# Float attention of three-layer cross attention: key-major scores instead of transposed probabilities

### What does this kernel compute?

```python
q = (layer_norm(x, gq, bq) @ Wq)          # 16 heads of 8 channels
k, v = split(layer_norm(ctx, gkv, bkv) @ Wkv)
attn = softmax(einsum('bhid,bhjd->bhij', q, k) * SCALE)   # 128 x 77 for each head
out = einsum('bhij,bhjd->bhid', attn, v) @ Wproj + bproj
x = x + out
x = x + gelu(layer_norm(x, gm, bm) @ W1 + b1) @ W2 + b2
```

### What does the change do?

Float units no longer compute probabilities with queries on the partitions and transpose them. The 77 keys are laid out in three blocks of 26 (the last two overlap by one key), so that four heads of 26 keys fill 104 partitions. The scores are computed twice: with queries on the partitions, for the maxima alone, and with keys on the partitions. Before exp the maxima are added to the second by a product with bfloat16 parts of the maxima, which TensorE has transposed. The first scores of the next unit are issued between the transposed scores of a unit (`SST`). Values and sums of exp come from products into four groups of 32 output partitions, one for each four heads, and the division follows on the 128 x 128 output. The values are computed for each block with the keys repeated for four heads and masked (`vrep`, `vmask`). Score banks are three pairs now for float units, the third being the banks of the transposes. All five orders are written anew; the first of TensorE had 7, 5, 3 and 3 `keep` in its first stages and has 1 of another form (`keep 1 3`, two products) there.

```diff
-TENSOR_ORDER = """keep 0 0 0 0 0 0 0
-T a1.0
...
+TENSOR_ORDER = """T a1.0
+proj a1.0
+keep 1 3
+val a1.0
+S 0 1
+T a1.2
+proj a1.2
+fold 0 1
+S 2
...
 pv 15
-keep 32
-proj a3.0
+keep 1
 projout 7
-S 16
-T a3.1
-S 17
 proj a3.1
-keep 32 32 32 32
+nmT 16 17
+ST 16 17
 T f1.2
-keep 32 32 32 32 32 32 32
-hidden f1.2.0 f1.2.1 f1.2.2 f1.2.3
-pT 32
-ffout f1.2.0
-pT 33
+keep 0 0
+hidden f1.2.0 f1.2.1
+pvF 8
+hidden f1.2.2
 S 18
-ffout f1.2.1 f1.2.2 f1.2.3
-S 19
-pT 34 35
-pv 16 17
+hidden f1.2.3
+ffout f1.2.0 f1.2.1 f1.2.2 f1.2.3
+nmT 18
+SST 18
+keep 4
+projF 8
 T a3.2
-projout 8
-keep 36
+nmT 19
+keep 4
 proj a3.2
-keep 36 36
-S 20
-pT 36
-S 21
-pT 37
-S 22
-pT 38
-pv 18
-pT 39
-S 23
-keep 40 40
-pT 40
-pv 19
-pT 41
-projout 9
-keep 42 42 42
-pT 42
-keep 43
-pv 20
-pT 43 44 45
-pv 21
-pT 46
+SST 19
+nmT 20
...
+        self.width = self.keys if self.quantised else len(STARTS) * SPAN
+        self.slot = k % 2 if self.quantised else k % SLOTS
...
-        kbd = [sb("k_by_head%d" % n, [P, B, QH, KEYS[n]], F32 if n == 2 else BF16) for n in range(LAYERS)]
+        kbd = [sb("k_by_head%d" % n, [P, B, QH, KEYS[n]], BF16) for n in range(2)]
+        kblk = sb("k_by_block", [P, B, len(STARTS), QH, SPAN])
+        hT4 = sb("normedT_by_block", [P, B, len(STARTS), QH, SPAN])
...
+        vsel = sb("v_by_quad", [ROWS4, B, QH, len(STARTS), QH * DH])
+        ones = sb("ones_by_quad", [ROWS4, len(STARTS), QH, DH])
...
-        ET = sb("expT", [M, 2, HU * P])
+        ET = sb("expT", [ROWS4, ERING, 2, len(STARTS) * P])
+        rs3 = sb("inv_sums3", [P, P])
...
-        S = ctx.enter_context(nc.psum_tensor("scores_or_hidden", [P, 4, 512], F32))
-
-        pT = ctx.enter_context(nc.psum_tensor("probsT", [P, HU * P], F32))
+        S = ctx.enter_context(nc.psum_tensor("scores_or_hidden", [P, 2 * SLOTS, 512], F32))
+        pT = S[:, 4:6, :].rearrange("p b c -> p (b c)")
+
...
+            def masked_values(job, m):
+
+                dve.wait_ge(s_vp3, m + 1)
+                dve.wait_ge(s_mask, 2)
+                dve.tensor_tensor(vsel[:, :, :, m, :].rearrange("j b q (h d) -> j (b q) h d", d=DH),
+                                  pre[0:ROWS4, 0:B * D].rearrange("j (q h d) -> j q h d", h=QH, d=DH),
+                                  vmask[:, m, :].unsqueeze(1).unsqueeze(3).to_broadcast([ROWS4, B * QH, QH, DH]),
+                                  ALU.mult).then_inc(s_vf, 1)
+
...
+                if u.quantised:
+                    by_head, axes = both.rearrange("p b (h j) -> p b h j", h=QH), AX.X
+                else:
+                    by_head, axes = both.rearrange("p b (m h j) -> p b h m j", h=QH, j=SPAN), AX.XY
+                dve.tensor_reduce(nm[:, u.k % 2, 0:2, 0:QH], by_head, axes, ALU.max, negate=True).then_inc(s_max, 1)
 
...
+                    dve.tensor_copy(nms[:, u.half, HU * u.half:HU * u.half + 12, 0].rearrange("p (b h) -> p b h", h=QH),
+                                    nm[:, u.k % 2, :, 0:QH]).then_inc(s_hi, 1)
...
-            def shift(u):
-
-                dve.wait_ge(s_max, u.k + 1)
-
-                dve.wait_ge(s_pT, 2 * (u.k - RING + 1))
-                bank = 2 * (u.k % 2)
-                dve.tensor_tensor(E[1][:, u.k % RING, :, 0:M].rearrange("p (b h) j -> p b h j", b=2),
-                                  S[:, bank:bank + 2, 0:QH * M].rearrange("p b (h j) -> p b h j", h=QH),
-                                  nm[:, u.k % 2, 0:2, 0:QH].unsqueeze(3).to_broadcast([P, 2, QH, M]),
-                                  ALU.add).then_inc(s_shift, 1)
...
+            def inverse_sums(u):
+                n = float_to(u.k) // 2
+
+                dve.wait_ge(s_pvF, n)
+                wait(dve, s_on, n - 1)
+                dve.reciprocal(rs3[:, :], sums_ps).then_inc(s_rs, 1)
+
+            def out_normalised(u):
+                dve.wait_ge(s_rs, float_to(u.k) // 2)
+
+                wait(dve, s_out, u.tail - 1)
+                dve.tensor_tensor(oTs[:, u.tail % 2, :], oT_ps, rs3[:, :], ALU.mult).then_inc(s_on, 1)
 
...
+                act.activation(nmT[half, :], nm_ps(u)[half, :], ACT.Copy).then_inc(s_nmE, 1)
...
+                    act.activation(ET[:, u.k % ERING, :, :], S[0:ROWS4, bank:bank + 2, 0:len(STARTS) * P],
+                                   ACT.Exp, scale=SCALE).then_inc(s_exp, 1)
...
+            def values_repeated(job, m):
+                nonlocal pre_reader
+                wait(pe, *pre_reader)
+                pe.wait_ge(s_rep, 1)
+                for b in range(B):
+                    last = pe.matmul(pre[0:ROWS4, b * D:(b + 1) * D], hT4[:, b, m, :, :].rearrange("c h j -> c (h j)"), wv[2],
+                                     start=True, stop=True)
+                last.then_inc(s_vp3, 1)
+                pre_reader = (s_vf, m + 1)
...
+            def max_transpose(u):
+                pe.wait_ge(s_lo, u.k + 1)
+                pe.transpose(nm_ps(u), nms[:, u.half, 0:H, :].rearrange("p h s -> p (h s)"), identb[:, :]).then_inc(s_nmT, 1)
+
+            def transposed_of(u, j, m):
+                quad = slice(32 * (2 * u.half + j), 32 * (2 * u.half + j) + 32)
+                return pe.matmul(S[0:ROWS4, 2 * u.slot + j, m * P:(m + 1) * P],
+                                 kblk[quad, u.b, m, :, :].rearrange("c h j -> c (h j)"), qs[2][quad, u.b, :],
+                                 start=m == 0, stop=False, skip_group_check=True)
+
+            def scores_transposed(u, beside=None):
+
+                pe.wait_ge(s_nmE, float_to(u.k))
+                if beside:
+                    scores_ready(beside)
+                for j in range(2):
+                    transposed_of(u, j, 0)
+                if beside:
+                    scores_of(beside, 0)
+                    scores_of(beside, 1).then_inc(s_S, 1)
+                for m in range(1, len(STARTS)):
+                    for j in range(2):
+                        transposed_of(u, j, m)
+                for j in range(2):
+                    quad = slice(32 * (2 * u.half + j), 32 * (2 * u.half + j) + 32)
+                    last = pe.matmul(S[0:ROWS4, 2 * u.slot + j, 0:len(STARTS) * P],
+                                     own_colb[quad, :, :].rearrange("c h j -> c (h j)"),
+                                     nmT[quad, :].unsqueeze(1).to_broadcast([32, len(STARTS), P]),
+                                     start=False, stop=True, skip_group_check=True)
+                last.then_inc(s_ST, 1)
+
+            def both_scores(u):
+
+                scores_transposed(u, Unit(u.k + 1))
...
+            def weighted_float(u):
+
+                nonlocal out_reader
+                wait(pe, *out_reader)
+                pe.wait_ge(s_exp, u.k + 1)
+                pe.wait_ge(s_vf, len(STARTS))
+                pe.wait_ge(s_ones, 1)
+                for m in range(len(STARTS)):
+                    for which in range(2):
+                        for q in range(QH):
+                            e = ET[:, (u.k - 1 + q // 2) % ERING, q % 2, m * P:(m + 1) * P]
+                            target = (sums_ps if which else oT_ps)[32 * q:32 * q + 32, :]
+                            weights = ones[:, m, :, :].rearrange("j h d -> j (h d)") if which else vsel[:, u.b, q, m, :]
+                            last = pe.matmul(target, weights, e, start=m == 0 and which == 0, stop=m == len(STARTS) - 1,
+                                             skip_group_check=True)
+                last.then_inc(s_pvF, 1)
+                out_reader = (s_on, float_to(u.k) // 2)
...
+            def project_float(u):
+                nonlocal pre_reader
+                wait(pe, *pre_reader)
+                pe.wait_ge(s_on, float_to(u.k) // 2)
+                pe.matmul(oF_ps, oTs[:, u.tail % 2, :], wo[u.layer], start=True, stop=True).then_inc(s_out, 1)
+                pre_reader = (s_res, u.tail + 1)
```

### What does the profiler show before the change?

How to read it: one execution, slowest core, us unless ns; L and a number is a source line. 1 busy time by engine, 2 the same in 40 slices (tenths; PEclk the granted TensorE clock), 3 DMA queues, 4 the chain that set the end, 5 groups by cost and what they waited for, 6 DMA issues and landing times.

```text
span 137.7 us, 2968 instructions; the slowest of 8 cores (135.4 to 137.7 us)
## 1 busy us (share of the span) xinstructions
PE 122.9 (89%) x895; PEld 79.7 (58%) x895; DVE 105.4 (77%) x323; ACT 92.6 (67%) x192; POOL 81.2 (59%) x181
## 2 busy tenths in 40 slices
PE   0799899988886997999899999999998998999992
PEld 0245345444443674667668887558774655777681
DVE  5665799999999999999998936874996997831401
ACT  2213466976666998879889956399658697865260
POOL 7422009795858697889878951655356676920400
PEclk9999999999999999999999999999999999999999
DMA  2578500000000000000000000000000000000011
GB/s 94 139 135 269 194 0 2 0 0 5 0 5 0 5 0 0 2 0 5 0 0 5 0 2 0 2 0 5 0 2 0 5 0 0 0 5 0 0 38 38
DMA packets 3629, 3.30 MB, mean 24 GB/s; under 512 B 491, under 2 KB 2847, under 8 KB 3615
## 3 DMA queue, kind: packets, MB, share of 16 engines
q1 hardware_dynamic: 3039, 2.52, 6.4%
q10 hardware_dynamic: 576, 0.61, 1.9%
HBM read 2.86 MB, written 0.26 MB: 23 GB/s over the span
## 4 chain that ended last, share of the span: by engine, by line
PE 47%; DVE 29%; issue 12%; POOL 6%; ACT 3%; POOLq 0%; DVEq 0%; ACTq 0%
PE probsT L1455 9%; PE probsT L1448 8%; DVE exp L1185 5%; PE scores_or_hidden L1418 5%; PE out L1479 5%; PE prelude L1517 4%; DVE neg_max L1127 4%; DVE sums L1158 4%; PE scores_or_hidden L1496 4%; POOL exp L1009 3%; DVE normed L1079 3%; PE prelude L1383 2%; PE prelude L1372 2%; PE scores_or_hidden L1498 2%; DVE neg_max_parts L1142 2%
## 5 line engine op out<-in xcount | busy, mean ns | idle before, releaser
L1009 POOL TENSOR_SCALAR exp<-exp,inv_sums_dw 128x77 f32<-128x77 f32 (+1 forms) x96 | 32.4, 355 | 6.8 <-DVE inv_sums_dw L1178 3.5
L1001 POOL TENSOR_TENSOR half_sums<-exp 128x312 f32<-128x312 f32 (+1 forms) x24 | 23.7, 987 | 16.0 <-ACT exp L1300 10.4
L1448 PE MATMUL probsT<-ident,exp 128*77 128x128 f32 (+1 forms) x192 | 29.0, 279 | 2.5 <-issue 1.0
L1455 PE MATMUL probsT<-zeros,identb 128*128 128x512 bf16 x73 | 23.4, 425 | 4.6 <-DVE head_of_channel L1023 4.2
L1448 PEld LDWEIGHTS probsT<-ident,exp 128*77 128x77 f32 (+1 forms) x192 | 21.5, 145 | 10.1 <-issue 6.2
L1127 DVE TENSOR_REDUCE neg_max<-scores_or_hidden 128x8 f32<-128x616 f32 (+1 forms) x24 | 22.3, 928 | 0.9 <-PE scores_or_hidden L1418 0.7
L1320 ACT ACTIVATE z_intT<-probsT,flip_c 128x512 bf16<-128x512 f32 (+1 forms) x32 | 21.5, 681 | 2.0 <-PE probsT L1448 1.9
L1310 ACT ACTIVATE exp<-exp,inv_sums_dw 128x77 f32<-128x77 f32 (+1 forms) x56 | 17.1, 361 | 3.6 <-DVE inv_sums_dw L1175 2.1
L1300 ACT ACTIVATE exp<-scores_or_hidden,c_scores 128x1024 f32<-128x1024 f32 (+1 forms) x16 | 15.1, 941 | 1.7 <-PE scores_or_hidden L1431 1.6
L1255 ACT ACTIVATE normedT<-prelude,columns 128x128 f32<-128x128 f32 (+2 forms) x15 | 7.6, 508 | 12.1 <-PE prelude L1372 11.6
L1158 DVE TENSOR_REDUCE sums<-half_sums 128x8 f32<-128x312 f32 (+1 forms) x24 | 12.8, 531 | 2.2 <-POOL half_sums L1001 2.2
(11 more groups left out here) (91 smaller groups left out, 214.5 us busy)
## 6 DMA issues: line engine op xcount, KB each, us to landing
w_att<-in_w_att SPq DMA_DIRECT2D x2, 256.0 KB, 9.7
ff_w<-in_ff_w SPq DMA_DIRECT2D x1, 512.0 KB, 11.2
mlp_w<-in_mlp_w SPq DMA_DIRECT2D x2, 256.0 KB, 11.5
rows<-in_rows ACTq DMA_DIRECT2D x1, 320.0 KB, 10.0
w_att<-in_w_att ACTq DMA_DIRECT2D x1, 256.0 KB, 3.6
x<-in_x SPq DMA_DIRECT2D x2, 128.0 KB, 3.7
ff_w<-in_ff_w SPq DMA_DIRECT2D x1, 256.0 KB, 12.4
out_x<-x SPq DMA_DIRECT2D x2, 128.0 KB, 1.8
```

What stands on the lines that cost most here:

```text
L1001: pool.tensor_tensor(halves[:, u.k % 2, :, 0:ne // 2], e[:, :, 0:ne // 2], e[:, :, ne // 2:ne], ALU.add).then_inc(s_half, 1)
L1009: last = pool.tensor_scalar(e, e, rr[:, u.k % 2, h:h + 1], rounding(u), ALU.mult, ALU.add)
L1448: last = pe.transpose(pT[0:u.keys, h * P:(h + 1) * P], E[u.layer > 0][:, u.k % RING, h, 0:u.keys], ident[:, :])
L1455: pe.matmul(pT[:, QH * P * (q % 2):QH * P * (q % 2 + 1)], identb[:, :], zeros_b[:, :], start=True, stop=True)
```

### How fast was the old version?

| | before |
|---|---|
| median of 3 runs | 141.27 us (140.62 to 141.43) |
| the profiled execution | 140.65 us, span 137.7 us on the slowest core (all: 135.4 to 137.7) |
| TensorE busy | 122.9 us, 89% |
| VectorE busy | 105.4 us, 77% |
| ScalarE busy | 92.6 us, 67% |
| GpSimd busy | 81.2 us, 59% |
| granted TensorE clock, slowest core | 1.00 |
| VectorE busy, 20 to 60 us | 38.74 of 40 us |
| VectorE busy, 95 to 120 us | 21.25 of 25 us |
| TensorE busy, 95 to 130 us | 33.76 of 35 us |

### What was expected?

TensorE, nearly without gaps, was taken to bound the float attention, VectorE close behind. Gains of 4 there, 1 before it and 1.5 at the start, less 1.5 for masked values, made 5 us: 136.0 us, range 130.5 to 141.0.

### Did it help?

Run time went up by 13.4%.

The kernel became slower. The median of the changed kernel is 161.11 us (160.03 to 163.5), that of the kernel before in the same comparison 141.14 us; the ratio is 1.134, with a 95% interval of 1.130 to 1.139. The profiled execution took 160.15 us, and its slowest core, core 5, has a span of 158.4 us where core 4 had 137.7 us before.

The account below looks back on a forecast made before the run.

Parts of the forecast that it names:

- the waits and fillers go: Float attention, 95.4 to 130 us: TensorE's load stays at 2.5 to 3.5 us a unit, but waits and filling products vanish.
- 1.5 of 2.1 us at the start: Kernel start: five fillers stand on the chain for 2.13 us; without them perhaps 1.5 us is won.
- 1 us before the float stage: Just ahead of the float attention, where twelve fillers wait: 1 us won.
- 13 products in it: Float attention: most of 13 filling matmuls of 0.21 us each leave TensorE.
- a possible loss of part of the gain there only: Start: part of the 1.5 us may go to a later clock rise, as the first seven fillers took 0.45 us each.
- three maskings of 0.6 us in the quantised part: Between 20 and 60 us, VectorE 97% busy: three masked value operations of about 0.6 us each cost 1.5 us.
- The float stage, 4 us expected: Float attention of four batches, 95.4 to 130 us: 4 us won as waits and fillers go.
- the two cases named (1.5 or 3.0): Float attention: 48 value and sum passes per unit pair take 3.0 us at the old rate, 1.5 at twice it.
- the range of 0.9 to 1.2: Float attention: twelve transposed score passes and a maximum product take 0.9 to 1.2 us for each unit.
- The strongest way to end slower: Float attention: column groups don't overlap, 48 passes take 5.1 us a pair, kernel 144 us; slower overall had 0.12.

### Why was the prediction wrong?

The forecast was 136.0 us, faster; measured was 161.1 us, slower by 13%. The mark below is the moment at which ScalarE writes the transposed norms of the feed-forward block of batches 2 and 3, in the midst of the float stage: 91.4 us before, 104.9 after, with 46.3 and 53.5 us from there to the end of the slowest core's span. A unit is one batch and eight heads; units 16 to 23 are the float attention. A filler is a product with zeros that nobody reads, `keep` in the order.

**The main cause: the clock.** The change took 53 of 73 fillers out, and its float stage gives TensorE less to do between longer waits. The granted clock then falls to one half for 17 to 38 us on each of the eight cores; before, it was 3.4 us at most. With 93 fillers put back the changed kernel took 151.5 us instead of 161.1; with 41 of them in the float stage alone, 152.7 us. The kernel before, without its fillers, took 148.3 us instead of 140.0. Where the clock is held, the stretch from the mark to the end takes 46.4 to 46.5 us in every version of the new kernel; where it isn't, up to 54.3 us.

**The step that failed first** was that fillers are a cost which goes once the other engines have less to do ("the waits and fillers go"). They were read as time to win: 1.5 of 2.1 us at the start, 1 us before the float stage, 13 products in it. The start should have warned: that seven fillers took 0.45 us each and later ones 0.21 was read as a possible loss of part of the gain there only, and nowhere was it asked what a gap left by a filler does to the clock later. At the start the time won was wholly given back: first scores 0.7 us earlier, the next eight products at 0.42 us instead of 0.22, first exp 0.6 us later. (The 0.21 us is the pace of fillers in a chain of waits; the group's own row gives 0.381 us for one.)

**The second cause: work added ahead of the mark.** With the old orders of all engines up to the float stage, the old fillers there and 41 in it, the kernel took 150.8 us, and the mark is 7.5 us late on a core that kept its clock from 44 us on. The prediction priced three maskings of 0.6 us in the quantised part and took 1.5 us for them. The price of one was near (0.69 us), but the term left out that TensorE makes the values three times (24 passes, 3.3 us, where 8 took 1.1) and that blocks and maskings alternate through one bank: 6.3 us from the first block to the transpose behind them, where the old values took 2.0 us to the same point. Exp of unit 15 is 5.3 us late for it. Moved behind the last quantised work, in a run of its own, they cost nearly as much there: exp of unit 15 came back by 4.1 us, but the mark stayed at 98.7 to 99.3 us, against 98.9, and the kernel took 148.4 to 150.0 us, 1 to 2 us less. The remaining 2 us come at the passage to the float stage, where the output projection of unit 15 now stands behind the first float projection and scores (94.6 us instead of 86.4).

**The third cause: the new orders of the quantised part.** They cost less than the kernel with 93 fillers suggests. Its mark is at 103.3 us, but some 3 us of that are its own early fillers: in the changed kernel without them a core reaches the mark at 100.0 us, against 98.9 with the old orders, each with 3.4 us at half speed ahead of it. Of VectorE's 40 us between 20 and 60 us, 31.1 are busy after, in the changed kernel itself, and 38.7 were before. How much of this each change of place costs was not tried.

Taken from these marks, the 20.7 us between the two slowest cores are: 7.0 us of clock behind the mark (53.5 against 46.5), 2.8 us of clock ahead of it (104.9 against 102.1 on a core of the same execution with the same start and 3.4 us at half speed instead of 15.8), 2.1 us between the cores (102.1 against 100.0 with the same clock loss, the first 0.5 us behind at 15 us; before, cores differ by 2.2 us too), 1.1 us of order, 7.5 us of added work and passage, and 0.2 us left behind the mark. That is a reading of marks on single cores, of single executions in part. The clock behind the mark is firm, as all eight cores show it when 41 fillers are put in; the smaller terms could each be off by a microsecond or two.

**The float stage, 4 us expected.** The prices of the single steps were right. The 48 passes took 1.45 us at full clock, the better of the two cases named (1.5 or 3.0), and twelve transposed score passes with the maximum product 0.99 us where the clock was held, in the range of 0.9 to 1.2; in the changed kernel two units took 2.64 us, 1.32 each, with the clock at half. The strongest way to end slower, that column groups don't overlap, did not happen: 1.45 us / 48 = 30 ns for a pass, whose like with the whole array takes 107 ns (0.43 us for two of 256 columns). The Trainium skill, "TensorEngine Tiling (Array Packing)", section "Theoretical Speedup", gives up to four times where a dimension is at most 32, as the output columns of a group are here. Measured was 3.5 times.

But with the clock held the stage from the mark on takes 46.5 us against 46.3. With 93 fillers put back it divides so: exp of unit 18 starts 15.8 us after the mark (9.0 before), the last exp 12.9 us after that (15.3 before), and the end follows 17.8 us later (22.0 before). So 6.6 us are won behind exp of unit 18 and 6.9 us lost ahead of it. Its scores were complete at 113.9 us and it started at 119.1: ScalarE's new order has it behind the norms and queries of the next batches, where the old one had it ahead of them. That an order alone would win these 5 us was not run. Fillers on the chain don't account for the loss: behind the mark they take 4.2 us there, and 3.1 us before.

The range of 130.5 to 141.0 us, and 12% for slower, came of this: every term of risk but one was a price of an instruction, and the one on the state in which TensorE runs, the clock at the start, was held to the first microseconds.

### What carries over to other kernels?

Before work is taken off TensorE, or products that nobody reads are struck out, ask what the clock row will show: 41 fillers in the gaps of the float stage won 8.4 us, while 52 more ahead of it set the mark back by 3 us on cores that had kept their clock. So place them where the clock row falls, and read from the chain of waits whether they stand on it. After any new order, look at the clock of each core first, and only then at waits. Then ask of each engine's order what a ready input waits behind: here an exp whose scores were complete stood 5.2 us behind work for the next batches. When a new data layout needs its inputs more than once, price the repeats on the bottleneck engine and count the one buffer they pass through, not only the new operation on the engine that seemed short of time.

### What did the runs show of the hardware?

- A gapless stretch doesn't mean that the clock is back: on core 5 of the changed kernel TensorE was 7.99 of 8 us busy from 130 to 138 us, with a clock of 0.50.
- What half speed costs depends on what bounds the stretch: 3.4 us of it from about 38 us on cost some tenths of a microsecond at most in the kernel before (marks of 89.2 and 89.5 us on cores without and with it), and about 22 us of it in the float stage cost 7.0 us.
- The clock falls on each core by itself and at another time: in one execution of the changed kernel the cores' means went from 0.880 to 0.944 with the same program, and their spans from 152.4 to 158.4 us. Before, all spans lay within 2.3 us.
- In the first 20 us the clock row says 1.00 while products take up to twice their later time (3.32 us for eight folds in the changed kernel, 1.91 with its start filled). The length of a known product is the surer sign there.
